# Weight splits moved into neighbouring stages, more rows held, and the first attention's scores in pairs of tiles

## The edit

The weights of the first attention are loaded and split in the block of the input statistics, which now also ends each batch's statistics by itself. The shared expert's and the router's weights are loaded at the end of an earlier stage and split inside the projection before the expert block. The projection's last variance and power run in pieces of 24 and 8 tiles. The first attention scores pairs of tiles, two tiles behind the end of a batch's sums, with two buffers of sums, one PSUM bank for query projections where there were two, and no loop. The second shared expert holds 8 rows where it held 4, and the routed experts hold 11 (first) and 16 (second) where they held 8.

```diff
-def x_statistics(core, x_dram):
+def x_statistics(core, x_dram, w_dram, w_high, w_low):
...
-                for b in range(B):
+                sp.dma_start(core.x[:, 0:TB, :], x_dram[0, :, :, :]).then_inc(x_in[0], 16)
+                for k in range(KD):
+                    sp.dma_start(given[:, k, :], w_dram[k * P:(k + 1) * P, :]).then_inc(w_in[k], 16)
+                for b in range(1, B):
                     sp.dma_start(core.x[:, b * TB:(b + 1) * TB, :], x_dram[b, :, :, :]).then_inc(x_in[b], 16)
+
+            @block.scalar
+            def _(act):
+                for k in range(KD):
+                    act.wait_ge(w_in[k], 16)
+                    nc.scalar.activation(w_high[:, k, :], given[:, k, :], ACT.Copy).then_inc(high_done, 1)
 
             @block.vector
             def _(dve):
                 for b in range(B):
+                    at = slice(b * TB, (b + 1) * TB)
                     dve.wait_ge(x_in[b], 16)
                     for i in range(b * TB, (b + 1) * TB):
                         nc.vector.bn_stats(stats.halves[:, i, :], core.x[:, i, :]).then_inc(x_stats, 1)
-                dve.wait_ge(x_stats, T)
-                stats.aggregate(dve, 0, T, 0, core.mean_var[:, :, 0], 0.5)
+                    dve.wait_ge(x_stats, (b + 1) * TB)
+                    stats.aggregate(dve, b * TB, TB, b, core.mean_var[:, at, 0], 0.5)
+                    if b < KD:
+                        dve.wait_ge(high_done, b + 1)
+                        nc.vector.tensor_tensor(w_low[:, b, :], given[:, b, :], w_high[:, b, :].bitcast(F32),
+                                                ALU.subtract).then_inc(low_done, 1)
+                dve.wait_ge(low_done, KD)
 
             @block.gpsimd
             def _(pool):
-                stats.rstd(pool, core.rstd[:, :], 0, T, 0, core.minus_half[:, :], eps_added, rstd_done)
-                pool.wait_ge(rstd_done, 1)
+                for b in range(B):
+                    at = slice(b * TB, (b + 1) * TB)
+                    stats.rstd(pool, core.rstd[:, at], b * TB, TB, b, core.minus_half[:, at], eps_added, rstd_done)
+                pool.wait_ge(rstd_done, B)
...
+    X_PIECES = (slice(0, 24), slice(24, T))
...
-                pool.wait_ge(var_done, len(GROUPS_OF) + 1)
-                nc.gpsimd.tensor_tensor(core.rstd[:, :], var[:, :], core.minus_half[:, :], ALU.pow)\
-                    .then_inc(rstd_done, 1)
-                pool.wait_ge(rstd_done, len(GROUPS_OF) + 1)
+                for n, at in enumerate(X_PIECES):
+                    pool.wait_ge(var_done, len(GROUPS_OF) + (n + 1))
+                    nc.gpsimd.tensor_tensor(core.rstd[:, at], var[:, at], core.minus_half[:, at], ALU.pow)\
+                        .then_inc(rstd_done, 1)
...
+                if o_dram is not None:
+                    for n in range(shared.PARTS):
+                        shared.scalar_high(act, n)
...
+                    if o_dram is None and step < shared.PARTS:
+                        shared.scalar_high(act, step)
...
+                def norm_x(n):
+                    at = X_PIECES[n]
+                    dve.wait_ge(x_counted, at.stop)
+                    dve.wait_ge(rstd_done, next(m for m, (a, b) in enumerate(GROUPS_OF) if at.stop <= 2 * b) + 1)
+                    variance(x_halves, core.mean_var[:, :, 0], at, 0.5)
                 if o_dram is not None:
+                    for n in range(shared.PARTS):
+                        shared.vector_low(dve, n)
...
+                    if o_dram is None and 0 <= step - 1 < shared.PARTS:
+                        shared.vector_low(dve, step - 1)
...
-                dve.wait_ge(x_counted, T)
-                dve.wait_ge(rstd_done, len(GROUPS_OF))
-                variance(x_halves, core.mean_var[:, :, 0], slice(0, T), 0.5)
+                    if step == PAIRS - 1:
+                        norm_x(0)
+                norm_x(1)
+                dve.wait_ge(shared.low_done, shared.PARTS)
...
-        kv = ph.sb("kv", [P, KD, P + HPB])
+        kv = [ph.sb(f"kv{j}", [P, KD, P + HPB]) for j in range(2)]
...
-        z = [ph.sb(f"z{j}", [P, HEADS]) for j in range(2)]
+        z = [ph.sb(f"z{j}", [P, 2, KD, HPB]) for j in range(2)]
...
-        q_ps = [ph.ps() for m in range(KD)]
+        q_ps = ph.ps()
         kv_ps = ph.ps()
-        num_ps = ph.ps()
+        num_ps = ph.ps(2)
         kv_sum = kv_ps[:, 0:KD * (P + 1)].rearrange("p (k c) -> p k c", k=KD)
-        num = num_ps[:, 0:KD * (P + HPB)].rearrange("p (k c) -> p k c", k=KD)
+        num = num_ps[:, :].rearrange("p (t c) -> p t c", t=2)[:, :, 0:KD * (P + HPB)]\
+            .rearrange("p t (k c) -> p t k c", k=KD)
...
-        def slots(eng, slot):
-
-            def turn(b):
-                for w in range(TB):
-                    slot(b, w)
-            turn(0)
-            with eng.Fori(1, B - 1) as b:
-                turn(b)
-            turn(B - 1)
-            turn(B)
+        def slots(slot):
+
+            for at in range(T + TB + 2):
+                slot(*divmod(at, TB))
+
+        def pair_at(b, w):
+
+            pair = (b * TB + w - TB - 2) // 2
+            return pair if w % 2 == 0 and 0 <= pair < T // 2 else None
...
+                coming.sync_load(sp)
...
-                def scores(i, j):
-                    dve.wait_ge(s["numer"], i + 1)
-                    zj = z[j][:, :].rearrange("p (k h) -> p k h", k=KD)
-                    nc.vector.tensor_scalar(zj, num[:, :, P:P + HPB], 1e-6, None, ALU.add).then_inc(s["z_eps"], 1)
-                    dve.wait_ge(s["z_eps"], i + 1)
-                    nc.vector.reciprocal(z[j][:, :], z[j][:, :]).then_inc(s["z_done"], 1)
-                    dve.wait_ge(s["z_done"], i + 1)
+                def denominators(n):
+                    dve.wait_ge(s["numer"], n + 1)
+                    zn = z[n % 2][:, :, :, :]
+                    nc.vector.tensor_scalar(zn, num[:, :, :, P:P + HPB], 1e-6, None, ALU.add).then_inc(s["z_eps"], 1)
+                    dve.wait_ge(s["z_eps"], n + 1)
+                    flat = zn.rearrange("p t k h -> p (t k h)")
+                    nc.vector.reciprocal(flat, flat).then_inc(s["z_done"], 1)
+
+                def scores(n):
+                    dve.wait_ge(s["z_done"], n + 1)
                     for k in range(KD):
                         last = nc.vector.tensor_tensor(
-                            core.y[:, i, k * P:(k + 1) * P].rearrange("p (h c) -> p h c", c=DH),
-                            num[:, k, 0:P].rearrange("p (h c) -> p h c", c=DH),
-                            z[j][:, k * HPB:(k + 1) * HPB].unsqueeze(2).to_broadcast([P, HPB, DH]), ALU.mult)
+                            core.y[:, 2 * n:2 * n + 2, k * P:(k + 1) * P].rearrange("p t (h c) -> p t h c", c=DH),
+                            num[:, :, k, 0:P].rearrange("p t (h c) -> p t h c", c=DH),
+                            z[n % 2][:, :, k, :].unsqueeze(3).to_broadcast([P, 2, HPB, DH]), ALU.mult)
                     last.then_inc(s["y_done"], 1)
 
                 def slot(b, w):
                     i, j = b * TB + w, w % 2
+                    if w == 1 and 1 <= b <= B:
+                        keep_kv(b - 1)
...
-                    if w == 0 and real(i - 1):
-                        keep_kv(b - 1)
-                    if real(i - TB):
-                        scores(i - TB, j)
+                    if pair_at(b, w) is not None:
+                        denominators(pair_at(b, w))
+                    if w % 2 == 1 and pair_at(b, w - 1) is not None:
+                        scores(pair_at(b, w - 1))
...
-                    queries_of["group"] = b * GROUPS_B + (w + 2) // G
+                    g, h = queries_before(b, w)
+                    if w % G == 1 and real(g * G):
+                        parts_q(g, 0)
                     if real(i + 2):
                         high(i + 2, w + 2)
                     if real(i):
                         parts_k(i, j)
-                    g, h = queries_before(b, w)
-                    if w % G in (1, 2) and real(g * G):
-                        parts_q(g, w % G - 1)
+                    if w % G == 2 and real(g * G):
+                        parts_q(g, 1)
...
-                    ge(pe, s["q_relud"], g * KD + (m - 1))
+                    ge(pe, s["q_relud"], g * KD + m)
...
-                def score(b, w):
-
-                    i = b * TB + w
-                    pe.wait_ge(s["kv_done"], b * KD + KD)
-                    pe.wait_ge(s["q_done"], b * (GROUPS_B * KD) + (w // G + 1) * KD)
-                    ge(pe, s["y_done"], i)
-                    h, u = w // G, w % G
-                    for k in range(KD):
-                        last = nc.tensor.matmul(num[:, k, :], qT[h][:, k, u * P:(u + 1) * P], kv[:, k, :],
-                                                start=True, stop=True)
+                def score(n):
+
+                    b, w = 2 * n // TB, 2 * n % TB
+                    h = w // G
+                    pe.wait_ge(s["kv_done"], (b + 1) * KD)
```

(174 more changed lines are left out.)

79 lines of the change are left out of this document (21 added, 58 removed).

## The program it belongs to

```python
x = x + _layernorm(_L0_attn_ref(_layernorm(x), ...))   # linear attention, 16 heads of 16
x = x + _layernorm(_L0_ffn_ref(_layernorm(x), ...))    # top 2 of 8 experts, width 512, and a shared one
x = x + _layernorm(_L1_attn_ref(_layernorm(x), ...))   # softmax attention, 16 heads, 4 of keys and values
x = x + _layernorm(_L1_ffn_ref(_layernorm(x), ...))    # top 2 of 8 experts, width 192, and a shared one

def _L0_attn_ref(x, wq, bq, wk, bk, wv, bv, wo, bo):   # _fm(t) = elu(t) + 1
    q = _fm((x @ wq + bq).reshape(B, N, H, Dh))
    k = _fm((x @ wk + bk).reshape(B, N, H, Dh))
    v = (x @ wv + bv).reshape(B, N, H, Dh)
    kv = jnp.einsum('bnhd,bnhe->bhde', k, v)
    z = 1.0 / (jnp.einsum('bnhd,bhd->bnh', q, k.sum(axis=1)) + 1e-06)
    scores = jnp.einsum('bnhd,bhde,bnh->bnhe', q, kv, z)
    return scores.reshape(B, N, D) @ wo + bo

def _L0_ffn_ref(x, ...):
    shared = jax.nn.silu(xt @ sg_w.T) * (xt @ su_w.T) @ sd_w.T
    probs = jax.nn.sigmoid(xt @ router_w.T + routing_bias)
    topk_p, topk_idx = jax.lax.top_k(probs, TOP_K)
    ...
    h = jax.nn.silu(g) * u
    y = jnp.einsum('tei,ehi->teh', h, wd)
    return (shared + jnp.einsum('te,teh->th', w, y)).reshape(orig_shape)
```

## Where the time went without the edit

| | value |
|---|---|
| median of three executions | 2037.38 us (2036.07 to 2038.02) |
| profiled execution | 2039.27 us, span 2037.4 us |
| busy over the span | PE 82%, PEld 47%, DVE 71%, ACT 53%, POOL 20% |
| 100 to 120 us (first attention) | PE 19.10, DVE 15.22, ACT 9.06 us busy, clock 1.00 |
| 160 to 180 us (its end) | PE 12.69, DVE 8.74, ACT 3.14 us busy, clock 0.67 |
| 180 to 200 us (first projection) | PE 16.86, DVE 11.76, ACT 9.79 us busy, clock 0.91 |
| 240 to 260 us (split, first join) | PE 0.51, DVE 4.91, ACT 3.07 us busy, clock 0.50 |
| 500 to 560 us (routed experts) | PE 60.00, DVE 29.22 us busy, clock 1.00 |
| 1620 to 1640 us (split, second join) | PE 3.88, DVE 6.76, ACT 3.79 us busy, clock 0.50 |

### One profiled run, no edit

One profiled execution on the slowest core, in us unless ns is written; L12 is line 12 of the kernel. 1 busy time (PEld: TensorE's weight loads), 2 busy tenths in 40 slices (PEclk: granted clock), 3 DMA queues, 4 the chain that ended last, 5 costly groups with the idle time before them and its releaser, 6 DMA issues. The chain is left out here.

```text
span 2037.4 us, 42355 instructions
## 1 busy us (share of the span) xinstructions
PE 1664.2 (82%) x15122; PEld 947.8 (47%) x15122; DVE 1451.3 (71%) x2836; ACT 1078.3 (53%) x2184; POOL 413.0 (20%) x533
## 2 busy tenths in 40 slices
PE   2897358989999993767999999999997458989950
PEld 1775248976666662321222222222225347867740
DVE  4775685754444446869999999999935785646657
ACT  1443414543333332434999999999993424434422
POOL 2000205631222222220000000000000206624432
PEclk9997758999999996876999999999998759989985
DMA  5600004541122113431121111120005103324445
GB/s 202 275 0 6 31 2 149 162 129 50 58 59 60 58 55 125 124 90 53 37 60 48 44 50 46 49 60 24 17 17 166 34 1 111 117 86 126 120 150 174
DMA packets 113056, 164.43 MB, mean 81 GB/s; under 512 B 20246, under 2 KB 89756, under 8 KB 110556
## 3 DMA queue, kind: packets, MB, share of 16 engines
q1 hardware_dynamic: 97340, 117.85, 19.6%
q0 software_dynamic: 15520, 43.93, 5.9%
HBM read 89.07 MB, written 72.37 MB: 79 GB/s over the span
## 5 line engine op out<-in xcount | busy, mean ns | idle before, releaser
L1500 DVE TENSOR_REDUCE sa_row_max<-psum 128x1 f32<-128x1024 f32 x512 | 582.5, 1216 | 12.2 <-PE psum L1382 12.1
L1483 ACT ACTIVATE sa_probs<-psum 128x512 f32<-128x512 f32 x1024 | 549.9, 597 | 37.3 <-PE psum L1433 27.7
L1413 PE MATMUL psum<-sa_probs,sa_v_now 128*32 128x256 f32 (+1 forms) x3840 | 321.0, 406 | 0.1
L1382 PE MATMUL psum<-v_k_max,v_q_stack 48*128 48x512 f16 x1024 | 301.0, 398 | 24.4 <-DVE sa_row_max L1500 16.2
L1433 PE MATMUL psum<-v_q_stack,sa_k_main 49*128 49x512 f16 x1024 | 309.8, 385 | 1.7 <-ACT sa_probs L1483 1.2
L1953 PE MATMUL psum<-m0w_all,m0fx_xt_high 128*128 x568 | 192.9, 381 | 0.6 <-DVE m0fx_xt_low L1885 0.6
L1433 PEld LDWEIGHTS psum<-v_q_stack,sa_k_main 49*128 49x128 f16 x1024 | 64.6, 94 | 221.0 <-ACT sa_probs L1483 209.5
L1413 PEld LDWEIGHTS psum<-sa_probs,sa_v_now 128*32 128x32 f32 x3840 | 75.7, 108 | 189.8 <-issue 100.0
L1899 DVE TENSOR_TENSOR m0fx_ht_low<-psum,m0fx_ht_high 128x512 f16<-128x512 f32 x71 | 49.1, 692 | 134.4 <-ACT m0fx_ht_high L1867 134.4
L1844 POOL DMA_INDIRECT y_rows<-m0fx_y_sb,m0fx_x_in x71 | 68.1, 959 | 273.2 <-DVE m0fx_y_sb L1906 273.2
L1861 ACT ACTIVATE m0fx_gate<-psum 128x512 f32<-128x512 f32 x71 | 42.4, 597 | 152.8 <-PE psum L1953 148.4
(11 more groups left out here) (349 smaller groups left out, 3372.0 us busy)
## 6 DMA issues: line engine op xcount, KB each, us to landing
x_rows<-la_blank SPq DMA_DIRECT2D x18, 1032.0 KB, 8.2
v_q_stack<-q_scratch SPq DMA_DIRECT2D x192, 64.0 KB, 2.5
m0fx_x_in<-x_rows SPq DMA_DIRECT2D x71, 129.0 KB, 2.1
m1fx_x_in<-x_rows SPq DMA_DIRECT2D x71, 129.0 KB
m0fs_stage<-in_up SPq DMA_DIRECT2D x16, 512.0 KB
m0g_got<-y_rows SPq DMA_DIRECT2D x32, 256.0 KB, 3.9
o_scratch<-sa_o_sb POOLq DMA_DIRECT2D x32, 256.0 KB, 2.5
wo_o_in<-o_scratch SPq DMA_DIRECT2D x32, 256.0 KB, 3.6
```

The costliest lines, as they stand in the source:

```text
L1382: nc.tensor.matmul(mx_ps[m % 2][:, half * 512:(half + 1) * 512], q_stack[h][side:side + ROWS, head, qt * P:(qt + 1) * P], k_max[side:side ...
L1413: last = nc.tensor.matmul(o_ps[32 * g:32 * g + 32, cols], v_now[:, kt, kv, :], probs[(GROUPS * step + g) % 16][:, cols], start=(kt == 0), ...
L1483: nc.scalar.activation(probs[at % 16][:, :], st_ps[bank_of(at)][:, :], ACT.Exp, scale=0.25 / (QK_SCALE * QK_SCALE)).then_inc(s["expd"], 1)
L1500: nc.vector.tensor_reduce(row_max[n % 2][:, at % QT, column:column + 1], mx_ps[m % 2][:, :], AX.X, ALU.max).then_inc(s["maxed"], 1)
```

## Measured

Change in run time: -2.3%.

The changed kernel takes 1990.27 us (median of 8 executions, 1983.95 to 1991.65), the kernel before 2037.70 us in the same session (8 executions). The ratio is 0.9765, 95% interval 0.9752 to 0.9778: 47.4 us less. The forecast was 1993 us.

A forecast was written before the change was run, and what follows sets the result against it. Where the change acts, TensorE and serial joins between stages were taken to bound the kernel in turn; 7.7 + 14.3 + 14 + 7.5 + 1 = 44.5 us off 2037.4 gave 1993 us, range 1983 to 2004.

The forecast's parts named there:

- The joins behind the projections: From the last root's start to router work after each projection: 18.7 and 17.1 us shrink, net 14.3 and 14 us off.
- The opening: Start to the first attention's first normalisation: moves from 36.26 to about 28.6 us, 7.7 us off.
- the last roots, on 8 tiles: Opening: last reciprocal roots of x on 8 columns instead of 32, helping bring the first normalisation to about 28.6 us.
- The first attention: First attention: most of TensorE's 10.8 us wait ahead of the score matmuls freed, net 7.5 us off.
- pairs and the lag: First attention: pairs and a two-tile lag free most of 10.8 us waiting, 5.8 for divisions and 4.9 for key-value sums.
- caution about the single bank: End of the first attention: one bank for queries puts their two halves in series; no separate size given.
- The rows held: Expert stages: holding more rows saves only about 1 us, because the routed experts keep TensorE full.
- The way to slower (the clock): After the first join: clock at 0.50 for 100 us longer through the shared expert costs 50 us, about 2043; slower 0.02.

## Looking back

### Why the prediction was right

The forecast was 1993 us and the kernel takes 1990.27 us. The main cause is what the forecast named: serial work between two stages, during which TensorE did nothing, went out of the way. With the splits of the shared experts' weights alone put back between the stages, the ratio to the kernel before rose from 0.9765 to 0.9854 (intervals 0.9752 to 0.9778 and 0.9837 to 0.9871), about 18 of the 47 us. That the sum came out so close is partly luck: the opening gave 1.6 us less than forecast, the second routed experts came out 3.1 us shorter where 1 us was forecast for all rows held, and a good part of the first attention's gain had another source than the forecast gave.

**The joins behind the projections (forecast 14.3 and 14 us).** A join is the stretch from a projection's last statistics to the router's first normalisation. The traces have 13.7 and 14.4 us less for each projection and its join. What went are the split blocks, 12.5 and 10.45 us when put back, less about 1.2 and 1.5 us that the same splits cost inside the projections; and 2.95 us a join by the power in two pieces, which came back in the kernel with one piece. That makes 14.3 us at the first join and 11.9 us at the second, where 2.5 us are left over. They show as a block that took 11.3 us before the change and 10.45 us when put back, and as a projection ahead of it of 82.5 and 80.6 us, with no splits inside either time; why these differ is open. The forecast expected 2.4 us from the last variance, where the last root can start, to the router. It is 3.2 us, because the power of the first 24 tiles holds GpSimd for another 1.1 us when the last 8 are ready.

**The opening (forecast 7.7 us).** This is the term that was mis-sized: the first normalisation moved from 36.26 to 30.14 us, 6.1 us, and not to 28.6. The step that failed is that the last roots, on 8 tiles, would end earlier. They end at 26.02 us where the 32-tile power ended at 26.20 us. The power is 3.8 us shorter, but the last batch's statistics on VectorE end at 23.16 instead of 19.32 us; before and after:

```profile
16.61 2.71 DVE L203 BATCH_NORM_STATS2 in_x_halves<-x 128x6 f32<-128x256 f32 x8 [0.18 <-DMA x<-in_L_attn_x]
```

```profile
20.46 2.70 DVE L184 BATCH_NORM_STATS2 in_x_halves<-x 128x6 f32<-128x256 f32 x8
```

VectorE now also works out each batch's variance and subtracts the weights between the statistics, and is no longer waiting for `x` when the last batch's turn comes. Taking this work away would not have given back all 3.8 us: the weights are loaded ahead of the later batches of `x`, and the last of these was issued at 6.1 us and landed at about 18.5 us, where it had landed at 16.6 us. So the gain is the split block alone. What still lies between the roots and the first normalisation is the bias load, issued at 26.80 us when the attention's own block begins and landed 3.3 us later. With the opening as before, the first normalisation was at 36.60 us and the ratio 0.9795.

**The first attention (forecast 7.5 us).** The stage lost 8.4 us, all of it ahead of the last key map: a middle batch takes 28.0 us for 30.5, with TensorE busy 26.67 us against 27.17 and VectorE 21.11 against 23.69. The end, 21.2 us from the last key map to the last division, did not change. Here the number was about right, but the way to it was only half right. The forecast read 10.8 us of TensorE's waiting ahead of the scores, 5.8 of them for the previous tile's division, and let pairs and the lag free most of it and shorten the end. The waits for divisions all stood in the end and are nearly all still there, 5.1 us. What went in the body, the stage up to the last key map, is the wait for the sums, more than half of the wait for the key maps, and busy time. TensorE's waits in the body (engine, line, waited for: us, times, longest), before in 62 to 155 us and after in 55 to 141 us:

```profile
PE psum L820 <- DVE la_k_map L677: 4.9, 10, 1.1
PE psum L833 <- DVE la_kv L694: 4.1, 3, 1.4
PE psum L787 <- DVE la_xhat L649: 1.1, 1, 1.1
```

```profile
PE psum L795 <- DVE la_xhat L655: 2.5, 6, 1.0
PE psum L828 <- DVE la_k_map L683: 1.8, 5, 0.4
```

L820 (L828 after) adds to the key-value sums, L833 scores, and L787 (L795 after) turns a tile. Over the whole stage TensorE waits 5.2 us less (22.6 to 17.4 us) and is busy 3.2 us less (117.9 to 114.7 us). Most of that busy time is the score matmuls', 20.2 us where it was 23.5: the same 128 of them, at 0.31 us each, run eight in a row instead of four and overlap more. The forecast had no term for this. The waits in the end, before in 155 to 177.5 us and after in 141 to 163 us:

```profile
PE psum L833 <- DVE y L705: 5.8, 5, 1.2
```

```profile
PE psum L843 <- DVE y L714: 5.1, 3, 2.0
...
PE psum L828 <- DVE la_k_map L683: 1.9, 1, 1.9
...
PE psum L818 <- ACT la_q_relu L771: 1.4, 1, 1.4
```

L843 (L833 before) are the scores, waiting for a division of `y`. L818 is the second half of the queries, which waits until ScalarE has emptied the bank of the first half. With two banks TensorE did not wait there, so the forecast's caution about the single bank was right. In the end pairs make three waits for divisions out of five, though a pair more is left to score. The page "PSUM — Partial Sum Buffer" of the Trainium skill, section "Specifications (TRN2)", gives 8 banks of 512 float32 values a partition. By the page a pair of tiles, 2 x 272 columns here, needs two banks, and with all eight in use one had to come from somewhere. No run here shows that limit. With the attention as before the stage took 140.3 us with its loop and 141.0 us written out straight, so the loop had no part in it; what pairs, lag and buffers each gave was not taken apart.

**The rows held (forecast 1 us).** Open. Holding 4 rows in the second shared expert and 8 in the routed experts again, as before, cost 1.0 us by the medians and 7.3 by the ratios; the second routed experts took 1.2 us more than in the changed kernel, and 0.7 us of TensorE's waiting for rows came back. The 3.1 us by which that stage is shorter in the profile after is not accounted for beyond that.

**The way to slower (the clock).** The forecast named a clock that stays at 0.50 for 100 us longer, through the shared expert, as the way to about 2043 us. It did not come. TensorE's granted clock in the router stretch is at the lower level, 1.2 GHz, for most of it in both kernels, and the stretch of the shared expert is nearly at 2.4 GHz in both; the busy times and the clock (seventh figure) of the two stretches before:

```profile
258.60:318.00 59.40, 36.40 (x440) 30.30 (x440) 44.58 (x196) 16.43 (x27) 9.30 (x18) 0.57 0.11 37
318.00:448.00 130.00, 125.23 (x1804) 118.43 (x1804) 88.38 (x151) 65.83 (x119) 70.87 (x85) 0.97 0.51 148
```

and after:

```profile
230.00:290.00 60.00, 36.50 (x437) 30.70 (x437) 44.79 (x196) 16.43 (x27) 9.79 (x19) 0.56 0.12 39
290.00:420.00 130.00, 124.58 (x1810) 118.01 (x1807) 88.60 (x151) 65.87 (x119) 70.61 (x85) 0.99 0.49 147
```

### What to carry to other kernels

A block that loads and converts weights between two stages costs its whole length, here 10 to 12.5 us, while the same conversions inside a stage whose engines wait now and then cost about 1.6 us or less. When a tail is cut into pieces, add up the engine that now does the pieces, and look at what its transfers queue behind: the opening's roots got 3.8 us shorter and ended at the same time, because the work put between the statistics and the weights loaded ahead of `x` made the statistics end 3.8 us later. A change of pairs for single tiles is worth looking at by stretches: a sum of waits over the stage (10.8 us here) does not say that more than half of it lies in the end, where pairs freed 0.7 us of the waits for divisions and the bank given away cost 1.4 us.

### What the runs showed of the hardware

A small operation of GpSimd took 0.83 us while VectorE subtracted two tiles in SBUF, and 0.20 us while VectorE took statistics of one. The timeline of the changed kernel's opening:

```profile
11.24 0.95 DVE L189 TENSOR_TENSOR w_qkv_low<-in_w_given,w_qkv_high 128x768 fp32r<-128x768 f32 x1
11.42 0.83 POOL L147 TENSOR_SCALAR in_x_var<-in_x_var 128x8 f32<-128x8 f32 x1 [9.82 <-DVE in_x_var L139]
...
20.46 2.70 DVE L184 BATCH_NORM_STATS2 in_x_halves<-x 128x6 f32<-128x256 f32 x8
20.63 0.20 POOL L147 TENSOR_SCALAR in_x_var<-in_x_var 128x8 f32<-128x8 f32 x1 [1.77 <-DVE in_x_var L139]
```

The first of the two ends at 12.25 us, just behind the subtraction's 12.19 us, as if it had waited for it. The page "SBUF — State Buffer" of the Trainium skill, section "SBUF: two separate sides", says that a VectorE operation with two SBUF inputs and a GpSimd operation that reads SBUF exclude each other for a whole instruction; the 0.83 against 0.20 us agrees.

GpSimd's power took 1.39 us on 4 columns, 1.63 us on 8, 4.55 us on 24 and 5.43 us on 32. On 8 columns it took up to 2.03 us inside the projection; the 1.69 us that the forecast took for 8 columns is a mean of calls on 8 and on 4. The changed kernel, 0 to 330 us, by shape:

```profile
L342 POOL TENSOR_TENSOR wo_rstd_y<-wo_var,minus_half 128x8 f32<-128x8 f32 x3 | 5.7, 1896 | 39.9 <-DVE wo_var L483 39.9
L349 POOL TENSOR_TENSOR rstd<-wo_var,minus_half 128x24 f32<-128x24 f32 x1 | 4.5, 4545 | 1.8 <-DVE wo_var L483 1.8
L342 POOL TENSOR_TENSOR wo_rstd_y<-wo_var,minus_half 128x4 f32<-128x4 f32 x2 | 2.8, 1388 | 9.3 <-DVE wo_var L483 9.3
L349 POOL TENSOR_TENSOR rstd<-wo_var,minus_half 128x8 f32<-128x8 f32 x1 | 1.6, 1632 | 0.0
```
